# A new order of one attention step's work on three engines, and the router's choice made once for all sequences

**Profile.** The page is one execution under the profiler, slowest core; times in us unless marked ns, Lnnn a source line. Parts: engine busy times, 40 slices in busy tenths (PEclk is TensorE's granted clock), DMA queues, the critical chain, the costliest instruction groups (busy, mean ns, idle before and its releaser), DMA issues.

```text
span 1480.5 us, 37357 instructions
## 1 busy us (share of the span) xinstructions
PE 1382.4 (93%) x14187; PEld 1130.0 (76%) x14250; DVE 1119.5 (76%) x2214; ACT 871.1 (59%) x1501; POOL 396.4 (27%) x470
## 2 busy tenths in 40 slices
PE   6587879999999998999999999999999999999997
PEld 1121237777777776999999999988989889999997
DVE  3377768999999985786557777878778777677776
ACT  4688847777778875433235666666566665433331
POOL 6500054444444431022111211111111110133333
PEclk9899999999999999999999999999999999999999
DMA  9999962223223211221115778777777776444365
GB/s 341 386 374 367 412 178 59 67 72 78 64 71 78 57 59 72 81 94 43 43 44 196 269 244 271 248 258 246 264 270 237 257 252 240 155 139 135 128 230 195
DMA packets 77905, 269.41 MB, mean 182 GB/s; under 512 B 9696, under 2 KB 10336, under 8 KB 71392
## 3 DMA queue, kind: packets, MB, share of 16 engines
q1 hardware_dynamic: 61360, 223.88, 41.8%
q0 software_dynamic: 16432, 44.05, 11.3%
HBM read 224.12 MB, written 43.78 MB: 181 GB/s over the span
## 4 chain that ended last, share of the span: by engine, by line
PE 27%; DVE 12%; issue 10%; ACT 8%; DMA 3%; another core or an unknown queue 0%; DVEq 0%; ACTq 0%; SPq 0%
PE up_ps L554 4%; PE up_ps L556 4%; PE up_ps L555 4%; DVE w_split L1740 4%; ACT w_split L1658 4%; DMA w_stage<-packed 3%; PE down_ps L555 3%; PE down_ps L556 3%; PE down_ps L554 3%; DVE h L1882 2%; ACT h_hi L1681 1%; DVE w_split L1741 1%; PE S L555 1%; PE S L554 1%; PE S L556 1%
## 5 line engine op out<-in xcount | busy, mean ns | idle before, releaser
L554 PE MATMUL up_ps<-xT_hi,w_split 128*128 128x256 f32 x1008 | 289.4, 287 | 10.5 <-DVE h L1901 8.6
L556 PE MATMUL up_ps<-xT_hi,w_split 128*128 128x256 f32 x1008 | 285.8, 284 | 0.0
L555 PE MATMUL up_ps<-xT_lo,w_split 128*128 128x256 f32 x1008 | 285.7, 283 | 0.0
L1681 ACT ACTIVATE h_hi<-h 128x256 fp32r<-128x256 f32 (+1 forms) x192 | 80.2, 418 | 267.3 <-DVE h L1882 206.3
L554 PEld LDWEIGHTS up_ps<-xT_hi,w_split 128*128 128x128 f32 x1008 | 193.4, 192 | 14.3 <-issue 11.8
L555 PEld LDWEIGHTS up_ps<-xT_lo,w_split 128*128 128x128 f32 x1008 | 193.6, 192 | 1.2
L556 PEld LDWEIGHTS up_ps<-xT_hi,w_split 128*128 128x128 f32 x1008 | 193.6, 192 | 0.0
L1626 POOL DMA_INDIRECT xr<-x_rows,slot_tokens x71 | 76.7, 1081 | 420.4 <-PE S L2045 376.0
L1658 ACT ACTIVATE w_split<-w_stage 128x1408 fp32r<-128x1408 f32 (+1 forms) x120 | 165.6, 1411 | 21.4 <-DMA w_stage<-packed 19.7
L554 PE MATMUL down_ps<-w_split,h_hi 128*128 128x512 f32 (+1 forms) x405 | 159.7, 394 | 4.3 <-DVE H L1860 4.3
L556 PE MATMUL down_ps<-w_split,h_lo 128*128 128x512 f32 (+1 forms) x405 | 160.8, 397 | 0.0
(11 more groups left out here) (322 smaller groups left out, 3371.9 us busy)
## 6 DMA issues: line engine op xcount, KB each, us to landing
W<-table SPq DMA_DIRECT2D x48, 1280.0 KB, 9.5
w_stage<-packed SPq DMA_DIRECT2D x80, 704.0 KB
w_stage<-packed SPq DMA_DIRECT2D x40, 768.0 KB, 4.4
slot_rows<-y_rows SPq DMA_DIRECT2D x32, 512.0 KB
xr<-x_turned SPq DMA_DIRECT2D x31, 512.0 KB
x_rows<-x SPq DMA_DIRECT2D x32, 256.0 KB, 2.1
x_turned<-x2T SPq DMA_DIRECT2D x32, 256.0 KB, 3.8
out<-H SPq DMA_DIRECT2D x32, 256.0 KB
```

Source lines behind the costliest of these rows:

```text
L554: pe.matmul(out, a_hi, b_hi, start=first, stop=False)
L555: pe.matmul(out, a_hi, b_lo, start=False, stop=False)
L556: return pe.matmul(out, a_lo, b_hi, start=False, stop=last)
L1681: act.activation(h_hi[odd][0:f, j, :], h[0:f, j, :], ACT.Copy).then_inc(h_hi_done, 1)
```

**Old kernel.**

| what | before |
|---|---|
| runs, us | 1479.66, 1486.5, 1893.55 (median 1486.5) |
| span of the profiled execution, us | 1480.5 |
| PE, DVE, ACT busy in 325 to 372 us (47 us of attention steps) | 45.24, 42.79, 37.38 us |
| PE, DVE, ACT busy in 600 to 640 us (first blocks of the experts) | 40.00, 32.65, 12.30 us |
| granted clock of PE in 325 to 372 us | 1.00 |
| one scaling of the keys, bn_stats, bn_aggr, row maximum of y on DVE | 0.69, 0.68, 0.17, 0.67 us |

**Task.**

```python
h = embedding_with_lora(x)                      # 32 sequences x 128 tokens, width 512
h = h + attention(layernorm(h), w_q, w_k, w_v, w_o)
h = h + experts(layernorm(h))

def attention(x):                               # 16 heads of 32; activations and weights quantized
    q, k, v = (bitlinear(x, w) for w in (w_q, w_k, w_v))
    attn = softmax(q @ k.T * 32**-0.5)
    return bitlinear(attn @ v, w_o)

def experts(x):                                 # 8 experts of 352, top 2, and a shared one of 704
    scores = softmax(x @ Wr.T)
    topk_scores, topk_idx = top_k(scores, 2)
    w = sum(one_hot(topk_idx) * topk_scores)
    routed = sum_e(w[e] * ((silu(x @ Wg[e].T) * (x @ Wu[e].T)) @ Wd[e].T))
    return routed + (silu(x @ Wsg.T) * (x @ Wsu.T)) @ Wsd.T
```

**Patch.** In attention each engine's order within a step is new. PE turns `z` and `outT` before the other work, splits the K projection around the shifted scores, projects Q after the maxima have been added, and puts O between the second and third of the four probability products; these now start only when the next Q has been scaled. The turned words of `z` and `z2` get a half bank each. DVE splits the maxima first, scales K and then Q ahead of the quantization's maximum, and adds the residual after it. ACT takes two exponentials before copying `aqT`. The router's exponentials and their sums are kept for all sequences, and the choice of two experts is made at the start of the expert stage by operations over 8 x 32 elements.

```diff
+            def normed(seq):
+                act.wait_ge(rstd_done, seq.next * RSTD)
+                act.activation(y[seq.b][:, :], row(H, seq.i), ACT.Identity, bias=shift[seq.b][:, 0:1], scale=rstd[seq.b][:, 1:2]).then_inc(y_done, 1)
+
+            def exps(seq, j, at):
+                act.wait_ge(shifted_done, seq.i * GROUPS + at)
+                act.activation(probT[:, j, :], S[:, j, :], ACT.Exp).then_inc(exp_done, 1)
+
             def body(ahead3, ahead2, ahead1, now, back1, back2, back3, back4):
+                if now.yes:
+                    act.wait_ge(max_turned, now.next)
+                    act.activation(maxT[:, :], bank[2][:, 0:T], ACT.Copy).then_inc(max_copied, 1)
+                if back2.yes:
+                    act.wait_ge(parts_done, back2.next)
+                    act.activation(logit_parts[:, :], bank[0][:, 0:T], ACT.Copy).then_inc(parts_copied, 1)
                 if back1.yes:
                     act.wait_ge(quant2_done, back1.next)
                     act.activation(z2[:, :], attn[:, :], ACT.Copy, bias=ROUNDER + LOW_HALF, scale=quant2[:, 0:1]).then_inc(z2_done, 1)
                 if now.yes:
-                    act.wait_ge(max_turned, now.next)
-                    act.activation(maxT[:, :], bank[2][:, 0:T], ACT.Copy).then_inc(max_copied, 1)
...
                 if back1.yes:
                     act.wait_ge(aq_turned, back1.next)
-                    act.activation(aqT[:, :, :], turned_words, ACT.Copy, bias=-LOW_HALF).then_inc(aqT_done, 1)
+                    act.activation(aqT[:, :, :], as_words(turned_z2), ACT.Copy, bias=-LOW_HALF).then_inc(aqT_done, 1)
                     if back1.i == SEQS - 1:
                         first_rows_hi(1)
                 if now.yes:
-                    act.wait_ge(shifted_done, now.i * GROUPS + 1)
-                    act.activation(probT[:, 0, :], S[:, 0, :], ACT.Exp).then_inc(exp_done, 1)
-                    act.wait_ge(shifted_done, now.i * GROUPS + 4)
-                    act.activation(probT[:, 3, :], S[:, 3, :], ACT.Exp).then_inc(exp_done, 1)
-                    act.wait_ge(shifted_done, now.i * GROUPS + 3)
-                    act.activation(probT[:, 2, :], S[:, 2, :], ACT.Exp).then_inc(exp_done, 1)
-                    act.wait_ge(shifted_done, now.i * GROUPS + 2)
-                    act.activation(probT[:, 1, :], S[:, 1, :], ACT.Exp).then_inc(exp_done, 1)
+                    exps(now, 2, 3)
+                    exps(now, 1, 2)
+                if back2.yes:
+                    act.wait_ge(neg_logit_done, back2.next)
+                    act.activation(e_logits[:, :, back2.i], bank[1][:, 0:EXPERTS], ACT.Exp, bias=neg_logit[:, 0:1],
+                                   accum_out=e_sums[:, bass.ds(back2.i, 1)]).then_inc(e_done, 1)
                 if ahead2.yes:
                     act.wait_ge(quant_done, ahead2.next)
                     after(act, xq_turned, ahead2.i - 1)
...
+            def scaled_keys(seq):
+                dve.wait_ge(scale_bc_done, seq.next)
+                dve.wait_ge(k_done, seq.next)
+                dve.tensor_tensor(K_T[seq.b][:, :, :], bank[1][:, :].rearrange("p (k t) -> p k t", k=KT), scale_bc[:, :].unsqueeze(1).to_broadcast([P, KT, T]), ALU.mult).then_inc(K_scaled, 1)
+
+            def row_max(seq, j):
+                dve.wait_ge(scores_done, seq.next * GROUPS)
+                dve.tensor_reduce(max_parts[:, j, 0, :], S[:, j, :].rearrange("p (m t) -> p m t", m=PER_GROUP), X_AXIS, ALU.max, negate=True).then_inc(max_done, 1)
+
+            def row_quant(seq):
+                dve.wait_ge(y_done, seq.next)
+                dve.tensor_reduce(absmax[:, :], y[seq.b][:, :], X_AXIS, ALU.max, apply_absolute_value=True).then_inc(absmax_done, 1)
+                dve.wait_ge(absmax_done, seq.next)
+                after(dve, spread_done, seq.i - 1)
+                dve.tensor_scalar(dequant[seq.b][:, :], absmax[:, :], QUANT_MIN, 1.0 / QMAX, ALU.max, ALU.mult).then_inc(dequant_done, 1)
+                dve.wait_ge(dequant_done, seq.next)
+                dve.reciprocal(quant[seq.b][:, :], dequant[seq.b][:, :]).then_inc(quant_done, 1)
+                dve.wait_ge(dequant_done, seq.next)
+                after(dve, V_done, seq.i - 1)
+                dve.tensor_scalar(v_scale[seq.b][:, :], dequant[seq.b][:, :], w_scale[:, 2:3], None, ALU.mult).then_inc(v_scaled, 1)
+
             def body(ahead3, ahead2, ahead1, now, back1, back2, back3, back4):
                 if back1.yes:
-                    dve.wait_ge(scores_done, back1.next * GROUPS)
-                    dve.tensor_reduce(max_parts[:, 3, 0, :], S[:, 3, :].rearrange("p (m t) -> p m t", m=PER_GROUP), X_AXIS, ALU.max, negate=True).then_inc(max_done, 1)
-                    dve.wait_ge(scores_done, back1.next * GROUPS)
-                    dve.tensor_reduce(max_parts[:, 2, 0, :], S[:, 2, :].rearrange("p (m t) -> p m t", m=PER_GROUP), X_AXIS, ALU.max, negate=True).then_inc(max_done, 1)
+                    dve.wait_ge(max_done, back1.next * GROUPS)
+                    dve.tensor_tensor(max_parts[:, :, 1, :], max_parts[:, :, 0, :], upper[:, :, 0, :], ALU.subtract).then_inc(max_split, 1)
+                    dve.wait_ge(max_split, back1.i * SPLIT + 1)
+                    dve.tensor_tensor(max_parts[:, :, 2, :], max_parts[:, :, 1, :], upper[:, :, 1, :], ALU.subtract).then_inc(max_split, 1)
                 if back2.yes:
                     dve.wait_ge(out_turned, back2.next * 2)
                     dve.wait_ge(inv_done, back2.next)
@@ -992,45 +1016,24 @@
                     dve.wait_ge(dequant2_done, back2.next)
                     dve.reciprocal(quant2[:, :], dequant2[:, :]).then_inc(quant2_done, 1)
                     dve.tensor_scalar(o_scale[:, :], dequant2[:, :], w_scale[:, 3:4], None, ALU.mult).then_inc(o_scaled, 1)
-                if back1.yes:
-                    dve.wait_ge(max_done, back1.next * GROUPS)
-                    dve.tensor_tensor(max_parts[:, :, 1, :], max_parts[:, :, 0, :], upper[:, :, 0, :], ALU.subtract).then_inc(max_split, 1)
-                    dve.wait_ge(max_split, back1.i * SPLIT + 1)
-                    dve.tensor_tensor(max_parts[:, :, 2, :], max_parts[:, :, 1, :], upper[:, :, 1, :], ALU.subtract).then_inc(max_split, 1)
-                if back3.yes:
-                    dve.wait_ge(logits_done, back3.next)
-                    dve.tensor_reduce(neg_logit[:, :], bank[1][:, 0:EXPERTS], X_AXIS, ALU.max, negate=True).then_inc(neg_logit_done, 1)
-                if ahead2.yes and ahead2.i not in (1, 2):
...
+                if now.yes:
+                    scaled_keys(now)
                     scaled_queries(now)
-                if now.yes:
-                    dve.wait_ge(scale_bc_done, now.next)
-                    dve.wait_ge(k_done, now.next)
-                    dve.tensor_tensor(K_T[now.b][:, :, :], bank[1][:, :].rearrange("p (k t) -> p k t", k=KT), scale_bc[:, :].unsqueeze(1).to_broadcast([P, KT, T]), ALU.mult).then_inc(K_scaled, 1)
                 if back1.yes and back1.i == SEQS - 1:
                     first_rows_lo(0)
+                if back3.yes:
+                    dve.wait_ge(logits_done, back3.next)
+                    after(dve, e_done, back3.i)
+                    dve.tensor_reduce(neg_logit[:, :], bank[1][:, 0:EXPERTS], X_AXIS, ALU.max, negate=True).then_inc(neg_logit_done, 1)
+                if ahead1.yes and ahead1.i > 1:
+                    row_quant(ahead1)
                 if back2.yes:
...
-                if back3.yes:
-                    dve.wait_ge(e_done, back3.next)
-                    dve.reciprocal(e_inv[:, :], e_sum[:, :]).then_inc(e_inv_done, 1)
-                    dve.wait_ge(e_inv_done, back3.next)
-                    dve.tensor_scalar(gate[:, :], e_logit[:, :], e_inv[:, 0:1], None, ALU.mult).then_inc(gate_done, 1)
-                    dve.wait_ge(gate_done, back3.next)
-                    dve.max(top_v[:, :], gate[:, :]).then_inc(top_v_done, 1)
-                    dve.wait_ge(top_v_done, back3.next)
-                    dve.max_index(top_i[:, :], top_v[:, :], gate[:, :]).then_inc(top_i_done, 1)
-                    dve.tensor_scalar(row(gate_values, back3.i), top_v[:, 0:TOP], 1.0, None, ALU.mult).then_inc(gates_kept, 1)
-                    dve.wait_ge(top_i_done, back3.next)
-                    dve.tensor_scalar(row(gate_experts, back3.i), top_i[:, 0:TOP], 1.0, None, ALU.mult).then_inc(gates_kept, 1)
                 if back2.yes and back2.i == SEQS - 1:
                     first_rows_lo(1)
                 if now.yes:
-                    dve.wait_ge(scores_done, now.next * GROUPS)
-                    dve.tensor_reduce(max_parts[:, 1, 0, :], S[:, 1, :].rearrange("p (m t) -> p m t", m=PER_GROUP), X_AXIS, ALU.max, negate=True).then_inc(max_done, 1)
+                    row_max(now, 1)
                 if back1.yes:
                     dve.wait_ge(out_turned, back1.i * 2 + 1)
```

(158 more changed lines are left out.)

145 lines of the change are left out of this document (15 added, 130 removed).

**Estimate beforehand.** The prediction took a loop through VectorE and TensorE to bound the attention step: about 7.0 us plus 1.89, 0.85, 1.17 and 0.2, 11.1 us, about as before. With 1 to 2 us charged and some 5 credited: 1482 us, range 1461 to 1499.

**After the run.**

| what | before | after |
|---|---|---|
| median of the timed runs, us | 1485.95 | 1543.04 |
| profiled execution's span, us | 1480.5 | 1540.4 |
| step of attention (scores to scores), us | 11.09 | 12.72 (every fourth 12.9) |
| PE, DVE, ACT busy in 325 to 372 us | 45.24, 42.79, 37.38 | 41.10, 39.52, 32.65 |
| end of the last router exponential, us | 590.32 | 644.06 |

What follows compares the result with a forecast made beforehand.

Steps and rivals of the forecast that it cites:

- the cost of the moved split: VectorE in the attention step: the splits' wait on the maxima, put at 0.1 us, came into the stretch to the queries.
- The way from the first maximum's start to the scaled queries' end: VectorE's stretch in each attention step, 6.61 us before the change, forecast at about 7.0 us in the new order.
- The loop that was to set the step: Attention: scores, maxima, scaled queries, probability products, O, next scores; forecast at 11.1 us, about the old step.
- the rest of it (4.1 forecast): TensorE's part of the loop: probability products 1.89 us, O about 0.85, scores 1.17, handover 0.2.
- The freed VectorE time turns into waiting: Attention step: taking out the router's choice frees 1.08 us of VectorE, but it precedes a wait for the scores.
- The expert stage was charged: After attention VectorE gets eleven more small operations, about 4 us, half in 2.73 us of idle; charge 1 to 2 us.
- The credit of 5 us: Attention: some 5 us gained from steps where the loop is shorter and from the easier tail.
- The way to slower that was named: Attention: scaled keys and queries come later than summed, each of 32 steps loses 0.6 us, giving 1506 us; slower by over 2% 0.09.

**Why the prediction was wrong.**

The forecast was no change, 1482 us; the kernel before took 1485.95 us and the changed one 1543.04.

The main cause of the measured outcome, 26 of the 57 us, is a hold that the new order brought about between VectorE and GpSimd. Nearly as much again (1.8% of the time) is the new order of attention itself, without the hold, and some 6 us are the router's batch.

The hold: the change put the subtraction that splits the row maxima right behind the maxima. In 23 of the 32 steps it now starts while GpSimd scales a row of H and takes 1.36 to 1.44 us in place of 0.17; three more, at the end of attention, are held for other lengths. Both inputs of this subtraction lie in SBUF, and each time it ended within 0.1 us of the end of a GpSimd instruction. With one wait added, so that GpSimd scaled its row only after the subtractions, and every other instruction in its new place, the subtraction took 0.17 us, the step went from 12.72 to 11.82 us, and the kernel took 1516.68 us. The Trainium skill, "SBUF — State Buffer", section "Who interferes with whom", says that a VectorE instruction with two SBUF inputs contends with a GpSimd instruction that reads SBUF, while one with at most one SBUF input does not, outside its two-port modes. The traces agree: the subtraction was held for 1.25 us, and with the split put back in its old place a product of 128 x 512 with one input in PSUM and a maximum over 128 x 512 with its one input in SBUF ran their usual 0.68 and 0.69 us inside a GpSimd scaling.

Point by point:

- The step that failed is the cost of the moved split. The forecast added 0.1 us for its wait on the maxima, and the wait and gaps did come to about that (0.13); but it carried the two subtractions over at what they took at their old place (0.29 us from the start of the first to the instruction behind them), and they took 1.54 at the new one. It asked only what they wait for by semaphore, and not what GpSimd does meanwhile. The way from the first maximum's start to the scaled queries' end was put at 7.0 us and measured 8.32, and 1.25 of the difference is this one instruction. The timeline of before had both signs: GpSimd's scaling, 1.85 us long, runs beside the maxima, and in the one step where weight splits made it late the subtraction at its old place took 1.82 us, and the step 12.40 in place of 11.09:

```profile
364.89 1.85 POOL L785 TENSOR_TENSOR H<-H,S_bc 128x512 f32<-128x512 f32 x1
...
367.94 0.16 DVE L997 TENSOR_TENSOR max_parts<-max_parts 128x16 f32<-128x16 f32 x1
...
500.93 1.83 POOL L785 TENSOR_TENSOR H<-H,S_bc 128x512 f32<-128x512 f32 x1
...
500.98 1.82 DVE L997 TENSOR_TENSOR max_parts<-max_parts 128x16 f32<-128x16 f32 x1
```

- The loop that was to set the step (scores, maxima, scaled queries, probability products, O, next scores) does close the step of the changed kernel: 8.32 us on VectorE, 0.10 to the products, 2.99 for products and O, 1.32 for the scores and the handover make 12.73. It was put at 11.1 us: besides the 1.3 on VectorE's way, the rest of it (4.1 forecast) took 0.3 more. And it was taken for the only limit. With GpSimd's row scaling behind the split the step stayed at 11.82. TensorE had its own longer way: the maxima turned, the second half of K, the maxima added, and only then Q, whose scaling TensorE must now await before the probability products. With the row statistics also off VectorE's way the time was the same, 1517.2 us, with VectorE idle 0.64 us until Q was projected. With Q projected ahead of the added maxima the step fell to 11.5 us and the kernel to 1508.18 us.
- "The freed VectorE time turns into waiting" held. With the router's batch alone the step stayed at 11.08 us and VectorE's idle time ahead of the maxima grew from 0.26 to 1.26 us.
- The expert stage was charged 1 to 2 us and cost about 6: with the batch alone the kernel took 1488.17 us against 1482.19. The forecast let half of the batch fall into 2.73 us of idle time before the first gate product. But that stretch is for the most part the change of stage itself, which the batch, too, comes behind (2.59 us idle). The first gate product starts 3.1 us later, measured from the last exponential, and the second choice adds 1.7 us before the second block's first gate product.
- The credit of 5 us for steps with a shorter loop and an easier tail did not come. The first two steps took 9.83 and 11.31 us against 10.15 and 10.83, and the last six 78.80 against 67.88. In the longest of them, 17.69 us, GpSimd's weight splits and a row scaling held the subtraction for 4.37 us; TensorE idled 3.80 us, and then worked 4.57 us at a granted clock of 0.50 (1.2 GHz), where it has 1.00 in the steady steps.
- The way to slower that was named, scaled queries that come later than summed, was the right place, but at 0.6 us a step, against 1.63, it was too small by more than half.

The sum by the ratios, each part the difference of two kernels' ratios to the kernel before: of 4.0%, the hold is 1.7, the batch 0.5, and the new order without the hold 1.8 (1.023 less 0.005). Of that last part, the place of the Q projection is 0.7. The rest, about 1.1%, belongs to the new attention step with its order and its PSUM places, and was not brought down to a single wait. In the traces it is 17.6 us from the first score products to the last (360.9 us with GpSimd's wait, the statistics behind the queries and Q projected earlier; 343.3 with the batch alone), of which 6.4 lie in the last six steps, where the weight splits still hold the subtraction, once for 3.17 us.

**What to carry to other kernels.**

When an instruction is moved, cost it at its new place: look across at what the other engines run there, above all at GpSimd beside a VectorE instruction with two SBUF inputs, and not only at the semaphores it waits for. Taking work off a busy engine gives nothing if an idle time that another engine ends stands behind it; and undoing one part of a bad order can leave the time where it was (with the split put back alone the kernel took 1538.22 us) when a second path of nearly the same length lies under it. A batch of planning work goes where its engine really waits for something else, not where its idle time is a boundary that the batch has to pass as well.

**What the runs showed of the hardware that was not expected.**

- An instruction of 128 x 16 elements was held for 4.37 us, through two weight splits on GpSimd (3.59 us together) and a row scaling (1.82). Its own size did not set the cost. It is not always held through a run of GpSimd's instructions: once it was let go after 1.29 us, between a weight split and a row scaling, and the subtraction behind it was held for 1.19 us by the scaling. What decides between the two was not tried.
- The row scaling on GpSimd itself had a median of 1.27 us with the added wait, and 1.85 us in the changed kernel, where it mostly followed the issue of an indirect DMA, whose record (1.65 us from 361.69) overlaps the scaling's start at 362.80. The longer record, then, likely holds waiting of its own; this was not tried apart.
- After an idle time of 3.80 us TensorE's granted clock was 0.50 (1.2 GHz) for the next 4.57 us: eight matmuls of the K projection took 1.03 us, where they take 0.62 at the full clock.
- A reduction that reads the 8 x 32 scores across experts took 0.60 to 0.63 us, where an elementwise operation over the same 256 elements took 0.42.
